# The last pair's measurement split by row tile in a recommendation tower

### What does this kernel compute?

```python
sup_r = jnp.einsum('bijd,bjd->bd', f, R)
sup_i = jnp.einsum('bijd,bjd->bd', f, I)
...
mr = sup_r @ meas_Mr.T - sup_i @ meas_Mi.T
mi = sup_r @ meas_Mi.T + sup_i @ meas_Mr.T
amp = jnp.sqrt(mr ** 2 + mi ** 2)
out = jax.nn.gelu(_ln(amp @ post_W.T + post_b, post_g, post_be), approximate=False)
```

### What does the change do?

For the last pair alone, behind the loop, `measure` is called twice, once for each row tile (128 columns), with the same weights. The first call stands ahead of the second tile's `turn_sup` and waits for the first tile's split sums and for the copy of the previous pair's result (`y_copied`), whose PSUM bank it writes. The second tile's turned sums go to banks 0 and 1 in place of 4 and 5, since banks 4 to 7 then hold the first half of the measurement. `meas_done` is raised by the second call only.

```diff
-            def turn_sup(r, par, has_before):
+            def turn_sup(r, par, has_before, first=4):
                 pe.wait_ge(sup_step, 2 * (r + 1))
                 if has_before:
                     pe.wait_ge(sup_lo, 3 * r)
-                turn(4, sup[par][:, 0, :], sup_turned)
-                turn(5, sup[par][:, 1, :], sup_turned)
-
-            def measure(q):
+                turn(first, sup[par][:, 0, :], sup_turned)
+                turn(first + 1, sup[par][:, 1, :], sup_turned)
+
+            def measure(q, rows=slice(0, W)):
 
                 pe.wait_ge(split.lo_done, PIECES)
-                pe.wait_ge(sup_lo, 6 * (q + 1))
+                pe.wait_ge(sup_lo, 6 * q + 3 * (rows.stop // P))
                 for d, b in enumerate((6, 7, 4, 5)):
                     cols = slice(d * P, (d + 1) * P)
                     for c, terms in enumerate((((0, 0), (1, 2)), ((1, 0), (0, 1)))):
                         for n, (m, x) in enumerate(terms):
                             for kt in range(DT):
-                                mm = mm3(pe, bank[:, b, c * W:(c + 1) * W], wm[0][:, m, kt, cols], wm[1][:, m, kt, cols],
-                                         sup_t[x][0][:, kt, :], sup_t[x][1][:, kt, :],
+                                mm = mm3(pe, bank[:, b, c * W + rows.start:c * W + rows.stop],
+                                         wm[0][:, m, kt, cols], wm[1][:, m, kt, cols],
+                                         sup_t[x][0][:, kt, rows], sup_t[x][1][:, kt, rows],
                                          (n, kt) == (0, 0), (n, kt) == (1, DT - 1))
-                    mm.then_inc(meas_done, 1)
+                    if rows.stop == W:
+                        mm.then_inc(meas_done, 1)
...
             q = RT // 2 - 1
-            turn_sup(RT - 1, 1, True)
-            measure(q)
+            pe.wait_ge(y_copied, q)
+            measure(q, slice(0, P))
+            turn_sup(RT - 1, 1, True, 0)
+            measure(q, slice(P, W))
             post(q)
```

More of the change, by code:

```diff
@@ L1632, in guess_inv, with split_sup @@
                 act.activation(inv, inv, ACT.Exp, scale=-0.5).then_inc(inv_guess, 1)
-            def split_sup(r, par, has_before):
+            def split_sup(r, par, has_before, first=4):
                 cols = slice(par * P, (par + 1) * P)
@@ L1641, in split_sup @@
                         act.wait_ge(meas_done, 2 * r)
-                    act.activation(sup_t[n][0][:, :, cols], bank[:, 4 + c, :].rearrange("p (d q) -> p d q", q=P),
+                    act.activation(sup_t[n][0][:, :, cols], bank[:, first + c, :].rearrange("p (d q) -> p d q", q=P),
                                    ACT.Copy, scale=scale).then_inc(sup_hi, 1)
@@ L1747, in _ @@
             step(LAST, True, True, False)
-            split_sup(RT - 1, 1, True)
+            split_sup(RT - 1, 1, True, 0)
             norm(LAST)
@@ L1818, in superpose, with split_sup @@
                 dve.tensor_tensor(sup[par], sup[par], ri[:, par, 1, :, :], ALU.add).then_inc(sup_step, 1)
-            def split_sup(r, par):
+            def split_sup(r, par, first=4):
                 cols = slice(par * P, (par + 1) * P)
@@ L1824, in split_sup @@
                     dve.scalar_tensor_tensor(out=sup_t[n][1][:, :, cols],
-                                             in0=bank[:, 4 + c, :].rearrange("p (d q) -> p d q", q=P), scalar=scale,
+                                             in0=bank[:, first + c, :].rearrange("p (d q) -> p d q", q=P), scalar=scale,
                                              in1=sup_t[n][0][:, :, cols].bitcast(F32),
@@ L1937, in _ @@
             step(LAST, True, True, False)
-            split_sup(RT - 1, 1)
+            split_sup(RT - 1, 1, 0)
             norm_eps(LAST, True)
```

### What does the profiler show before the change?

The page is one execution under the profiler, slowest core; times in us unless marked ns, Lnnn a source line. Parts: engine busy times, 40 slices in busy tenths (PEclk is TensorE's granted clock), DMA queues, the critical chain, the costliest instruction groups (busy, mean ns, idle before and its releaser), DMA issues. The chain is left out here.

```text
span 3230.6 us, 42208 instructions
## 1 busy us (share of the span) xinstructions
PE 3036.6 (94%) x16336; PEld 2544.0 (79%) x16336; DVE 1472.8 (46%) x2392; ACT 993.7 (31%) x1606; POOL 214.6 (7%) x283
## 2 busy tenths in 40 slices
PE   9999999998999999999799999999699999488886
PEld 7888888887888888888799999999488888256556
DVE  3222222222531144113466776666633442788881
ACT  3111111111621145112334333334323231444432
POOL 4000000000101121102000000000000000000000
PEclk9999999999999999999899999999899999799997
DMA  5222222231633455235422222222433322311100
GB/s 174 79 77 76 78 78 78 78 104 66 187 107 101 101 157 159 66 90 158 157 104 86 80 94 104 104 104 97 165 128 136 143 100 82 132 41 59 59 7 7
DMA packets 138969, 323.10 MB, mean 100 GB/s; under 512 B 22784, under 2 KB 55568, under 8 KB 132752
## 3 DMA queue, kind: packets, MB, share of 16 engines
q1 hardware_dynamic: 112880, 231.85, 21.2%
q0 software_dynamic: 26016, 90.28, 9.3%
HBM read 219.31 MB, written 102.76 MB: 100 GB/s over the span
## 5 line engine op out<-in xcount | busy, mean ns | idle before, releaser
L41 PE MATMUL psum<-w_hi,x_hi 128*128 128x512 f32 x1152 | 450.0, 391 | 7.6 <-DVE w_lo L205 7.6
L42 PE MATMUL psum<-w_lo,x_hi 128*128 128x512 f32 x1152 | 449.7, 390 | 0.0
L43 PE MATMUL psum<-w_hi,x_lo 128*128 128x512 f32 x1152 | 449.7, 390 | 0.0
L41 PE MATMUL psum<-h_hi,w_hi 128*128 128x512 f32 x1024 | 400.3, 391 | 3.8 <-DVE s_lo L502 3.2
L43 PE MATMUL psum<-h_hi,w_lo 128*128 128x512 f32 x1024 | 399.1, 390 | 0.0
L42 PE MATMUL psum<-h_lo,w_hi 128*128 128x512 f32 x1024 | 399.0, 390 | 0.0
L205 DVE TENSOR_TENSOR w_lo<-w_raw,w_hi 128x512 fp32r<-128x512 f32 x144 | 99.0, 692 | 559.1 <-ACT w_hi L171 558.9
L475 DVE TENSOR_TENSOR w_lo<-w_raw,w_hi 128x512 fp32r<-128x512 f32 x176 | 121.6, 691 | 440.6 <-ACT w_hi L417 439.6
L171 ACT ACTIVATE w_hi<-w_raw 128x512 fp32r<-128x512 f32 x144 | 90.8, 631 | 602.5 <-PE psum L43 602.4
L41 PEld LDWEIGHTS psum<-w_hi,x_hi 128*128 128x128 f32 x1152 | 217.0, 188 | 52.6 <-DVE x_lo L220 7.5
L417 ACT ACTIVATE w_hi<-w_raw 128x512 fp32r<-128x512 f32 x176 | 110.8, 630 | 464.8 <-PE psum L43 453.8
(11 more groups left out here) (243 smaller groups left out, 6013.3 us busy)
## 6 DMA issues: line engine op xcount, KB each, us to landing
w_raw<-in_w SPq DMA_DIRECT2D x320, 256.0 KB, 2.7
y_scratch<-y_rows POOLq DMA_DIRECT2D x64, 256.0 KB, 2.3
z<-y_scratch POOLq DMA_DIRECT2D x16, 1024.0 KB, 6.3
oT_scratch<-o_hi SPq DMA_DIRECT2D x16, 1024.0 KB, 3.9
oT_scratch<-o_lo SPq DMA_DIRECT2D x16, 1024.0 KB, 5.9
oT_hi<-oT_scratch SPq DMA_DIRECT2D x16, 1024.0 KB, 9.5
oT_lo<-oT_scratch SPq DMA_DIRECT2D x16, 1024.0 KB, 11.6
ri_in<-RI_scratch SPq DMA_DIRECT2D x8, 2048.0 KB, 7.9
```

Source lines behind the costliest of these rows:

```text
L41: pe.matmul(out, a_hi, b_hi, start=start, stop=False)
L42: pe.matmul(out, a_hi, b_lo, start=False, stop=False)
L43: return pe.matmul(out, a_lo, b_hi, start=False, stop=stop)
```

### What were the times without the change?

| what | value |
|---|---|
| time, median of 3 runs | 3231.52 us (3230.54 to 3232.02) |
| the profiled execution's own time | 3232.13 us |
| its span | 3230.6 us |
| TensorE matmul (PE) busy | 3036.6 us, 94% |
| TensorE weight load (PEld) busy | 2544.0 us, 79% |
| VectorE (DVE) busy | 1472.8 us, 46% |
| ScalarE (ACT) busy | 993.7 us, 31% |
| mean granted TensorE clock | 0.973 |

### What did the forecast say?

TensorE bounds the kernel, a chain over several engines its end: halves of 21.9 us each and 4.6 us between end at 3193.8 against 3182.46, 11.3 us later, set at 12 us: 3243.5 us, range 3237 to 3285.

### Faster or slower?

Slower: a run takes 0.91% more time than it did.

| what | before | after |
|---|---|---|
| time, median | 3231.77 us (3230.54 to 3233.51, 4 runs) | 3261.48 us (3260.63 to 3263.26, 4 runs) |
| ratio, 95% interval | | 1.0091 [1.0078, 1.0104] |
| span of the profiled execution | 3230.6 us | 3259.8 us |

What follows compares the result with a forecast made beforehand.

Steps and rivals of the forecast that it cites:

- The direction: Last pair's measurement: a 128-column product costs 0.114 us like a 256-column one, so the kernel gets slower; chance 0.82.
- The rival that was given a chance of 0.25: Last pair's measurement: short products leave two records each, a half costs 45 us at most, time near 3284 us; 0.25.
- The opening: First half starts in TensorE's gap (about 3145 to 3153.05), takes 21.9 us; turning and splitting follow, at most 4.6 us.
- the slow start "at a clock of 0.50": In the last pair's measurement: a start at the low clock, as before the change, could add 2 us.
- The sum: End of the last pair's measurement: 3193.8 against 3182.46, 11.3 us later, set at 12 us with the slow start.

### Why was the prediction right and wrong?

**The direction and its reason were right.** The prediction said that halving the columns of a split-precision product saves nothing, because its weights are loaded as often. Measured: 192 products of 128 columns took 21.66 us at a clock of 1.00 (0.113 us each), against 0.114 us for a product of 256 columns. Cut to 64 columns, a product still cost 0.11 us. This fits the reason given, that each product loads its own 128x128 weights: the weight loads filled that stretch (21.66 of 21.66 us), and with the columns at half and at a quarter their price is the part that is left. No run changed the loads themselves, so that it is the load, and not another fixed cost of a product, is argued and not shown. The Trainium skill, "TensorE: Matmul & The Clock Gate", section "LDWEIGHTS (loading the stationary operand)", puts a weight load at its columns divided by 1.2 in nanoseconds, so by an estimate from that page 107 ns for 128 columns. The 0.11 us of these runs at a clock of 1.00 agrees; the 0.21 us at 0.50 is not in that formula.

**The rival that was given a chance of 0.25 did not happen.** It had a short product run as two records, like the plain float32 ones, for 45 us a half and a time near 3284 us. (By its own terms, two halves of 45 us and 4.6 us between them from the end of the copy of the previous pair's result, it comes to some 3289 us.) The changed kernel has 192 more records than the one before for its 192 additional products, one each. Its second half came close to 45 us, but for another reason.

**The opening was as predicted.** The first half filled the 7.67 us in which TensorE had waited, and overran them by far: it started 0.04 us after the copy of the previous pair's result and ended 14 us after the sums were ready (at 3151.97). Turning and splitting took 3.54 us where at most 4.6 was allowed.

**The step that failed is the slow start "at a clock of 0.50", which could add 2 us.** The sum counted 0.7 us for it (11.3 us made 12), though the kernel before had lost 3 us to its slow start: 24.85 us in place of the 21.9 that 192 products take at 1.00. In the changed kernel it added 19.7 us: the second half took 41.23 us in place of 21.56, the time that the same 192 products took when the pause ahead of them was filled with other TensorE work. The prediction carried over from the kernel before that the clock comes back early in the measurement, as it had there after some 5.9 us of products. There it had been products of 256 columns behind which it came back. Behind split-precision products of 128 columns it did not, in 41 us without a pause. This is why 3261.48 us lies 18 us above the likeliest value of 3243.5. That it lies inside the range is luck: the range reached to 3285 us for a rival that did not happen.

**The main cause of the measured outcome, in two parts.** Of the 29.7 us, some 10 to 12 are the split itself: with the pause ahead of the second half filled, so that the clock stayed at 1.00, the kernel took 3242.94 us (512-column filling) and 3242.74 us (128-column filling), against 3232.95 and 3230.81 us for the kernel before, measured beside each. Twice as many products, each at the price of a whole one, cost more than the gap gave. The other 18 to 20 us are the clock: TensorE paused for 2.64 us while the sums were split, the clock fell to its lower level, and it stayed there through all of the 128-column products that followed. With that pause left in and the second half's products made 256 columns wide, the clock returned and the kernel took 3241.67 us, although it then did half of the measurement twice. The Trainium skill, on the same page, in "What's actually happening", says that activity releases the throttle. The second half did not bear that out, with 41 us of unbroken matmul records at 0.50; its 256-column form did, with 1.00 again after some 3.7 us.

### What carries over to other kernels?

Before splitting a product to fill a gap, price the pieces by their starts and not by their columns: where each piece loads its own weights, a narrower one may cost as much as the whole (here 64, 128 and 256 columns all cost 0.11 us). Then ask at which clock each piece runs: the pieces behind the pauses looked at here ran at 0.50 from their start or just behind it, and among the split-precision ones the clock came back behind products of 256 columns and not behind those of 128. If a short-column stage must stand behind a pause, filling the pause with products that nobody reads was worth 18.5 us here, and doing the stage wide, with work done twice, 19.8 us. Either way the kernel stayed some 9 to 12 us slower than without the split.

### What did the runs show of the hardware that was not expected?

- TensorE stayed at the low clock while it was busy. PE showed matmul records over 40.79 of 40.80 us of 128-column split-precision products while the granted clock stayed at 0.50. Behind the same pause, the same count of 256-column products was back at 1.00 some 3.7 us after the first of them.
- The same products held a high clock and did not regain it. With no pause between them, 128-column products ran at 1.00 for 47 us; behind the 2.64 us pause they stayed at 0.50 for 41 us.
- With the first half cut into 64 columns, even holding failed: the clock fell from 1.00 to 0.50 within 4.4 us of the first product, with no pause, and remained there for the rest of the tile.
- At 0.50 the price of a product follows the clock, not the columns: 0.21 us at 64, at 128 and at 256 columns.
- The number of columns alone does not tell the two cases apart. In attention, far ahead of the change, plain float32 products of 128 columns (two records each, L858) started at 0.50 after 13.65 us of idle time, and the clock came back among them. The changed kernel's timeline (columns as in the section on the result; in brackets the idle time before):

```profile
2276.39 6.21 PE L858 MATMUL psum<-wt,v 128*128 128x128 f32 x32 [13.65 <-DVE wt L996]
```

And its stretches:

```profile
2277.70:2281.40 3.70, 3.70 (x19) 3.70 (x19) 1.73 (x3) 2.45 (x4) 0.00 (x0) 0.50 0.00 0
2281.50:2284.80 3.30, 1.10 (x10) 0.91 (x9) 3.08 (x5) 2.52 (x4) 0.00 (x0) 1.00 0.00 0
```

Why the split-precision products of that width did not do the same in 41 us, no run here shows.
